# State-space gating split between three engines, and the wide attention's first values placed behind its queries

### Which function is being tuned?

```
u, res = split(x @ W_in);  u = silu(causal_conv(u))           # 256 inner channels
delta, Bm, Cm = split(u @ W_x);  delta = softplus(delta @ W_dt + b_dt)
step t:  s = exp(delta*A)*s + delta*Bm*u;   y_t = sum_n s[:, n]*Cm[n]     # 16 states n
y = (y + (sum_n s_final) * D) * silu(res);   x = x + y @ W_out

q, k, v = x @ Wq, ctx @ Wk, ctx @ Wv                          # 16 heads of 64, 120 keys and a null key
x = x + layernorm(softmax(q k^T / 8) v @ Wout)
```

### Which lines change?

In the state-space block: block 0 no longer has a `gated` call on DVE. Behind the scan of step 16 DVE only adds the last states (`last_sum`). ACT scales that sum with D and adds it to the accumulated sums, sequence by sequence, in 8 instructions of 128 columns (`sums_out`, behind its other work of step 16), and raises `y_read`. POOL multiplies with the gate, behind its product of step 19. Block 1 stays on DVE as `gated`, but adds and multiplies in one instruction for each sequence; the last step's product on POOL and its sum on PE are cut in two halves of four sequences, with a semaphore for each half, and the `W_out` matmuls of the first four sequences wait for the first half alone.

In the wide attention: `first_keys(0)` goes behind the `W_out` matmuls; `first_values` is dropped, and the two values are projected behind the first queries and behind the second scores, into other PSUM banks, with their ACT copies ahead of the first and second exponentials; a `spin` of 8 becomes one of 4.

```diff
@@ Mamba.tensor
         pe.wait_ge(*self.c_ready.upto(self.steps))
-        beside.first_keys(pe, 0)
-        pe.wait_ge(*self.yg_ready.upto(2))
         for b in range(B):
+            if b % 4 == 0:
+                pe.wait_ge(*self.yg_ready.upto(2 + b // 4))
             for c in range(2):
...
+        beside.first_keys(pe, 0)
         beside.first_keys(pe, 1)
-        beside.first_values(pe)
@@ sum_up
+        ends = s == self.steps - 1
         pe.wait_ge(*self.sc_ready.upto(s + 1))
         if s == self.N:
             pe.wait_ge(*self.y_read.upto(1))
         for h in range(2):
+            if h and ends:
+                pe.wait_ge(*self.sc_ready.upto(s + 2))
             m = pe.matmul(k.ps[:, 4 + h, :], k.ident, k.sC[s % 2][:, h * HALF:(h + 1) * HALF],
                           start=n == 0, stop=n == self.N - 1)
-        m.then_inc(self.y_done.sem, 1)
+            if h or ends:
+                m.then_inc(self.y_done.sem, 1)
@@ Mamba.scalar
             if s + 1 < self.steps:
                 self.spread_in(act, s + 1)
+            if s == self.N:
+                self.sums_out(act)
+
+    def sums_out(self, act):
+        k = self.k
+        j = k.col["ssm_d"]
+        act.wait_ge(*self.last_summed.upto(1))
+        k.achain.link(act.activation(k.s_last[:, 0, :], k.s_last[:, 0, :], ACT.Copy, scale=k.cols[:, j:j + 1]))
+        act.wait_ge(*self.y_done.upto(self.N))
+        for b in range(B):
+            t = act.activation(k.yg[:, 0, b * P:(b + 1) * P], k.ps[:, 4 + b // 4, b % 4 * P:(b % 4 + 1) * P], ACT.Identity,
+                               bias=k.s_last[:, 0, b:b + 1])
+        t.then_inc(self.y_read.sem, 1)
@@ Mamba.vector
-            if s == self.N + 1:
-                self.gated(dve, 0)
-        self.gated(dve, 1)
+            if s == self.N:
+                dve.wait_ge(*self.lasts_ready.upto(1))
+                self.last_sum(dve, 0).then_inc(self.last_summed.sem, 1)
+        self.gated(dve)
@@ gated
+        dve.wait_ge(*self.lasts_ready.upto(2))
+        c_.link(self.last_sum(dve, 1))
+        c_.link(dve.tensor_scalar(k.s_last[:, 1, :], k.s_last[:, 1, :], k.cols[:, j:j + 1], None, ALU.mult))
+        for b in range(B):
+            at = slice(b * P, (b + 1) * P)
+            if b % 4 == 0:
+                dve.wait_ge(*self.y_done.upto(self.steps + b // 4))
+            t = dve.scalar_tensor_tensor(k.yg[:, 1, at], k.ps[:, 4 + b // 4, b % 4 * P:(b % 4 + 1) * P],
+                                         k.s_last[:, 1, b:b + 1], k.gate[:, 1, at], ALU.add, ALU.mult)
+            if b % 4 == 3:
+                t.then_inc(self.yg_ready.sem, 1)
@@ Mamba.pool
+            for h in range(2) if s == self.steps - 1 else ():
+                at = slice(h * HALF, (h + 1) * HALF)
+                pool.tensor_tensor(k.sC[s % 2][:, at], k.s[s % 2][:, at], k.cb[s % 2][:, at], ALU.mult)\
+                    .then_inc(self.sc_ready.sem, 1)
...
+            if s == self.N + 3:
+                pool.wait_ge(*self.y_read.upto(1))
+                pool.wait_ge(*self.gate_ready.upto(4))
+                pool.tensor_tensor(k.yg[:, 0, :], k.yg[:, 0, :], k.gate[:, 0, :], ALU.mult).then_inc(self.yg_ready.sem, 1)
@@ WideCross
-    KEYS0, VALUES0 = (2, 3), (6, 7)
+    KEYS0, VALUES0 = (2, 3), (OB, PT0 + 1)
...
-        pe.wait_ge(*self.v_ready.upto(2))
+        pe.wait_ge(*self.k_ready.upto(2))
         self.queries(pe, 0)
+        self.project_values(pe, 0, self.VALUES0[0])
         pe.wait_ge(*self.clear.upto(1))
         for s in range(-2, self.STEPS + 2):
             if s + 2 < self.STEPS:
                 self.scores(pe, s + 2)
+            if s == -1:
+                self.project_values(pe, 1, self.VALUES0[1])
+            if s == 0:
+                pe.wait_ge(*self.v_ready.upto(2))
...
-                    spin(k, pe, PT0, 8)
+                    spin(k, pe, PT0, 4)
```

38 lines of the change are left out of this document (15 added, 23 removed).

### What does the profiler show before the change?

The page is one execution under the profiler, slowest core; times in us unless marked ns, Lnnn a source line. Parts: engine busy times, 40 slices in busy tenths (PEclk is TensorE's granted clock), DMA queues, the critical chain, the costliest instruction groups (busy, mean ns, idle before and its releaser), DMA issues.

```text
span 1038.7 us, 17545 instructions
## 1 busy us (share of the span) xinstructions
PE 959.3 (92%) x6786; PEld 719.2 (69%) x6786; DVE 622.4 (60%) x1287; ACT 485.5 (47%) x1115; POOL 336.5 (32%) x428
## 2 busy tenths in 40 slices
PE   6998999999889999999897988999999989989998
PEld 3555889975665789984333337777768976678997
DVE  6687735378777552232999985545666467862222
ACT  1664434446426454454654542444435447624443
POOL 3751299754166000010564653222120026310000
PEclk9899999999999899999898999999999999999999
DMA  5600011000010011002000001000000000000111
GB/s 122 206 9 11 1 43 48 23 22 2 1 42 1 11 42 41 31 19 103 1 0 0 1 0 42 1 2 1 1 1 1 1 1 2 2 12 21 41 41 31
DMA packets 32133, 25.50 MB, mean 25 GB/s; under 512 B 3564, under 2 KB 28336, under 8 KB 31795
## 3 DMA queue, kind: packets, MB, share of 16 engines
q1 hardware_dynamic: 32051, 24.39, 7.8%
HBM read 23.85 MB, written 0.52 MB: 23 GB/s over the span
## 4 chain that ended last, share of the span: by engine, by line
PE 68%; DVE 22%; issue 4%; ACT 3%; POOL 2%; SPq 0%; DMA 0%; DVEq 0%; POOLq 0%; ACTq 0%
PE banks L870 20%; PE banks L850 14%; DVE work L1445 6%; PE banks L361 4%; DVE banks L1437 3%; PE banks L352 3%; PE banks L1628 3%; PE banks L1636 3%; DVE work L522 2%; PE banks L384 2%; PE banks L1687 2%; PE banks L1675 1%; PE banks L1650 1%; PE banks L1284 1%; DVE work L514 1%
## 5 line engine op out<-in xcount | busy, mean ns | idle before, releaser
L915 ACT ACTIVATE work<-banks,keep 128x512 f32<-128x512 f32 x236 | 157.0, 687 | 182.9 <-PE banks L850 182.7
L870 PEld LDWEIGHTS banks<-keep,work 128*128 128x128 f32 x1888 | 222.1, 193 | 6.4 <-ACT work L915 1.2
L870 PE MATMUL banks<-keep,work 128*128 128x128 f32 x1888 | 223.4, 276 | 0.8 <-ACT work L915 0.8
L995 DVE SCALAR_TENSOR_TENSOR keep<-banks,keep 128x128 f32<-128x128 f32 x256 | 72.1, 344 | 194.6 <-PE banks L870 194.3
L850 PE MATMUL banks<-rounded 128*128 128x512 f32 x672 | 171.4, 401 | 2.7 <-DVE rounded L970 2.1
L850 PEld LDWEIGHTS banks<-rounded 128*128 128x128 f32 x672 | 121.3, 189 | 29.5 <-DVE rounded L970 3.3
L683 ACT ACTIVATE work<-banks,work 128x128 f32<-128x128 f32 (+1 forms) x448 | 121.2, 388 | 32.8 <-DVE work L514 26.9
L149 POOL TENSOR_TENSOR keep<-keep 128x4 f32<-128x4 f32 x26 | 26.9, 1033 | 276.0 <-DVE keep L128 235.8
L1499 POOL TENSOR_TENSOR work<-work,keep 128x1024 f32<-128x1024 f32 x32 | 75.7, 2365 | 80.8 <-DVE work L1445 78.3
L514 DVE TENSOR_REDUCE work<-banks 128x8 f32<-128x1024 f32 (+1 forms) x64 | 69.0, 1078 | 35.2 <-PE banks L352 32.1
L1339 PE MATMUL banks<-work,keep 128*128 128x512 f32 x128 | 68.8, 663 | 7.5 <-DVE work L1481 4.5
(11 more groups left out here) (274 smaller groups left out, 1397.6 us busy)
## 6 DMA issues: line engine op xcount, KB each, us to landing
keep<-in_L_ffn_w_dram SPq DMA_DIRECT2D x32, 256.0 KB, 3.1
keep<-in_L_ffn_W_dram SPq DMA_DIRECT2D x16, 256.0 KB, 3.0
keep<-in_L_xattn_Wkv_dram SPq DMA_DIRECT2D x1, 2048.0 KB, 8.5
keep<-in_L_ffn_expert_w_dram SPq DMA_DIRECT2D x8, 128.0 KB, 2.5
keep<-in_L_ffn_expert_w_dram SPq DMA_DIRECT2D x1, 1024.0 KB, 7.7
keep<-in_L_attn_conv_w_dram SPq DMA_DIRECT2D x1, 1024.0 KB, 7.8
keep<-in_ctx_dram SPq DMA_DIRECT2D x1, 960.0 KB, 8.5
keep<-in_x_dram SPq DMA_DIRECT2D x2, 256.0 KB, 3.3
```

The lines of the kernel that those rows point to most:

```text
L870: m = pe.matmul(k.ps[:, 4 + n % 2, j * P:(j + 1) * P], k.hT[n % 2][:, c, j * P:(j + 1) * P], w2[c], start=c == 0, stop=c == self.nf - 1)
L915: act.activation(k.hT[n % 2][:, c, :], k.ps[:, c, :], self.func, bias=bias, scale=scale)\
L995: ins = dve.scalar_tensor_tensor(acc[:, t, :], k.ps[:, 4 + n % 2, j * P:(j + 1) * P], k.w[:, 8 * t + e:8 * t + e + 1], acc[:, t, :], ALU.m ...
```

### What were the times without the change?

| | us |
|---|---|
| median of 3 runs | 1039.74 (1036.75 to 1040.91) |
| the profiled execution | 1040.45 |
| its span, first to last instruction | 1038.7 |
| around the span | 1.75 |

### Did it help?

Run time went down by 0.75%.

| | before | after |
|---|---|---|
| median, measured side by side (6 runs each) | 1040.16 us | 1031.37 us |
| lowest and highest run | 1036.58 to 1041.50 | 1027.88 to 1033.77 |
| the profiled execution | 1040.45 | 1033.77 |
| its span | 1038.7 | 1031.9 |

The ratio of the times, after to before, is 0.9925, with a 95% interval from 0.9901 to 0.9949. Two repetitions gave 0.9907 (0.9881 to 0.9933) and 0.9927 (0.9901 to 0.9953). The change makes the kernel faster by about 8 us; the forecast was 1031.2.

What follows compares the result with a forecast made beforehand. In the loop DVE sets the pace at 3.66 us a step, with 6.51 us lost to block 0's gating. Loop 5.2 plus end 3.3 gives 8.5 us off the median of 1039.74: 1031.2 us, range 1027 to 1035.5.

Steps and rivals of the forecast that it cites:

- reduction on DVE: Loop, after scan 16: DVE keeps adding block 0's last states, 0.35 us long, charged as a loss of 0.3 us.
- clock behind PE's stand: Loop: PE's clock may fall after standing 1.8 us for ACT; loss taken as 1.0 us, bounds 0 and 3.6.
- POOL's gate product: Loop, step 19: a second POOL product of 2.34 us delays POOL's next product but not DVE; price 0.
- the loop, of 6.5: Block 0's gating, scans 17 to 20: of 6.5 us lost, 5.2 gained after 0.3 for reduction and 1.0 for clock.
- queries, from the last product: Block's end: the wide attention's first queries come 12.85 us after POOL's last product starts, against 17.25: 4.4 us gained.
- first value: Wide attention: the first value projection, 1.8 us, fills PE's 0.83 us gap after the queries; loss 0.9, bounds 0 and 1.8.
- second value: Wide attention: the second value projection, behind the second scores, adds 1.8 us, partly offset; loss 0.25, bounds 0 and 1.8.
- the end: Block's end and wide attention's start: 4.4 us gained at the queries, less 0.9 and 0.2 for the values: 3.3 us.
- two rows that disagreed: Profile before: PE returned at full speed after standing 1.66 us at the steps' end, slow after 1.34 at their beginning.
- The rival that the clock stays low for two sums: Loop, behind PE's stand: the clock costs 3.6 us instead of 1.0, giving 1033.8 us; chance of the clock rival 0.2.
- a sign of being wrong: Loop: DVE waiting for PE's B row in steps 19 and 20 with slow passes would show the forecast wrong.
- The slower rival: Loop: the clock falls at the stand and stays low, 2.5 us more per step, 1045 after six steps; chance 0.03.

Runs made afterwards that it cites:

- the code moved: The changed kernel with eight more waits on DVE just ahead of the scan loop, for a semaphore raised long before: 1033.61 us in its one run.
- the loop alone: The kernel before with only block 0's gating moved to ACT and POOL, block 1 and the wide attention as before: 1036.91 us, ratio 0.997.
- the old order of the keys: The changed kernel with the wide attention's old order: first keys ahead of `W_out`, values behind the second keys, spin of 8: 1033.97 us, ratio 0.9941.
- the undivided product: The changed kernel with POOL's last product in one piece, one sum and one wait for the eight gated adds: 1035.48 us in its one run.
- the second trace of the same kernel: The changed kernel run once more, unaltered, for another trace: 1032.03 us, ratio 0.9907.
- the new order: Alone: the kernel before with only the wide attention's first keys and values in the changed kernel's order: 1041.35 us, ratio 1.0020.
- a stand of 3.97 us: The changed kernel with ACT's eight adds of block 0's gating done twice over, so that PE stands longer: 1039.40 us in its one run.
- the variants that fill or cut the stand: The changed kernel with six unused matmuls in PE's stand: 1031.04 us; with ACT's adds reported in halves: 1031.41; with halves and two unused matmuls: 1031.02.

### Why was the prediction right, step by step?

| term | forecast | in the profiled execution | in other traces |
|---|---|---|---|
| reduction on DVE | -0.3 | -0.07 | -0.07 |
| clock behind PE's stand | -1.0 (0 to -3.6) | -2.45 | 0 in three, -1.5 to -2.5 in four |
| POOL's gate product | 0 | 0 | 0 |
| step 21 | not foreseen | -0.35 | -0.35; 0 with the code moved |
| the loop, of 6.5 | 5.2 | 3.6 | 6.1 where the clock held |
| queries, from the last product | 4.4 | 4.56 | 4.55 |
| first value | -0.9 | -0.72 | -0.72 |
| second value | -0.25 | -0.14 | -0.14 |
| the end | 3.3 | 3.7 (3.85 to the end of the span) | 3.7 |

*The loop.* ACT's nine instructions were put at 2.50 us with their gap and took 560.29 - 557.79 = 2.50; the stand was put at 1.8 and is 1.76. That the lateness of ACT and PE costs nothing at full clock is what three traces show with 10.98 us. The step that failed in size is **the clock**: I took 1.0 us between two rows that disagreed. No trace shows such a value. In the seven other traces with this stand and with ACT's adds done once, it held in three (the loop alone, the old order of the keys, the undivided product: 10.98 each) and fell in four, at 1.52 to 2.49 us. With the profiled one, the mean over all eight is 1.4. So 1.0 was tolerable as a mean and wrong as a picture: the term has separate values, here 0, 1.5 and 2.5, and which of them an execution gets is not settled by the loop's code. In the three traces of the unaltered kernel it fell each time; but where the old order of the keys held it, the code up to the stand and behind it in the loop is the same. The row at the loop's start, on which half of the price rested, is such a case itself: behind a stand of 1.35 us the two matmuls took 1.19 us in the profiled execution and 0.70 in the second trace of the same kernel. The rival that the clock stays low for two sums describes the profiled execution: 2.47 and 3.78 us for the two sums, DVE waiting for the rows in steps 19 and 20, which I had named as a sign of being wrong. In this term, then, the rival's case came true and not the forecast's. It cost 2.45 and not 3.6; the first sum was slow only in part (2.47 us, not 3.75).

*The end.* `W_out` at +3.82 against +3.8 and the queries at +12.69 against +12.85 are as worked out. One step inside is different and cancels: the scaling slipped in between POOL's halves (614.16 to 614.83; the first half ended at 613.53 + 1.27 = 614.80), while I had it wait for both. DVE then stood for PE's half sum until 616.08, at +2.55 and not the +2.4 that I gave the sum, and from the adds' first half to `W_out` 0.14 more passed; so the early case came out where I had put the late one, and that +3.8 was met to 0.02 us is luck. The rule behind it, that a two-port VectorE instruction and GpSimd exclude each other for a whole instruction (the Trainium skill, SBUF — State Buffer, Who interferes with whom), agrees with the 0.67 us here and the 1.75 beside the undivided product. The first value costs 0.72 because the gap that it fills is there as read; the second, 0.14. What bounds the queries is DVE's normalising, which ended at 626.00; PE had gone on from the keys to the transposes at 624.57, as forecast.

*The sum.* The prediction counted on the two edits at the end only as a whole and was right there; had I priced them one by one, by their own rows, I would have given nearly all to the halves, as the expectation for the old order shows (scores near +16.0; they came at +17.40). In truth the halves alone give 1.84, and the new order gains only with them.

*The median.* The forecast 1031.2 stands beside 1031.37, and that they agree to 0.2 us is luck. The medians moved by 8.8, 9.8 and 5.4 us in the three comparisons with the changed kernel (by the ratios 7.8, 9.7 and 7.6), the spans of the two traces by 6.8. The sum of 8.5 lies 1.7 above that. 1.45 of it is the clock behind the stand, 0.35 step 21, and 0.7 the start and the beginning of the loop, which the change does not touch; against these, the reduction and the terms of the end cost 0.8 less than I had allowed. The slower rival, a clock that does not come back, was not seen in any trace: even behind a stand of 3.97 us PE was at full speed two sums later (1.99 us at 575.29).

The changed kernel remains the best of those that were run, with the variants that fill or cut the stand not to be told from it.

### What carries over to other kernels?

Work that fills a wait is right only as long as the wait is there: when a change shortens the wait, look at what stands in it, and move both in one step, since alone either can bring little or nothing (here 1.84 and -1.1 us of the 3.84 together). A term that hangs on the clock takes separate values, so keep them as cases with chances and do not take a number between them; and remember that what is saved at one stand may be lost at another, as it was in three of six traces here. A move off the engine that sets the pace is priced by what is queued behind it, here by PE's next row, and not by how well the other engine does the work.

### What did the runs show of the hardware?

- The same stand of PE of 1.76 us, with the same work ahead of it, was followed by 2.4 GHz in three traces and by a fall to 1.2 GHz in five; one of 0.73 or less by 2.4 GHz in three of three, and stands of 3.97 (one trace) and 4.54 us (two) by 1.2 GHz. What decides after a stand of 1.76 us stays open; the time that the loop's start took went with it. Near 831 us a stand of 1.5 us was followed by a fall in four of the fourteen traces.
- A run's time follows its mean granted clock. In the eight runs of the changed kernel beside the variants, three at 0.989 took 1028.3 to 1029.3 us, three at 0.982 or 0.983 took 1031.2 to 1032.3, two at 0.980 or 0.981 took 1034.7 to 1035.6. That spread is nearly as wide as the whole gain, so the medians of the parts need not add up to that of the whole.
- DVE paused for 0.35 us at a fixed place of its instruction stream in eleven of eleven traces, with 8 KB of code coming 0.66 to 0.93 us behind it; with eight waits more ahead of it the pause was gone from that step, and the code came in the step before.
- An instruction of DVE that POOL locks out gets in between two instructions of POOL that follow one another without a gap: 0.67 us instead of 1.75.
